# Query and key projection as three reduced-precision products, buffers cleared by ScalarE, and rotated q and k stored in two transfers

### What does this kernel compute?

```python
mod = (_silu(c) @ wmod).reshape(16, 6, 1, -1)
sa, ca, ga, sb, cb, gb = (mod[:, n] for n in range(6))
...
h = _layernorm(x) * (1 + ca) + sa
Q, K, V = (split_heads(h @ W) for W in (Wq, Wk, Wv))
Q, K = _rope(Q), _rope(K)
scores = where(causal, einsum('bhqd,bhkd->bhqk', Q, K) / sqrt(8), -inf)
x = x + ga * ((softmax(scores) @ V merged) @ Wo)
h = _layernorm(x) * (1 + cb) + sb
# comb: each token's two experts' weights, those past the capacity dropped
y = sum over experts e of comb[:, e] * ((silu(h @ g_e) * (h @ u_e)) @ d_e)
x = x + gb * (y + shared experts on h)
```

### What was edited?

- The projections of q and k: the weights and h1 are split into a high and a low part in F32R (weights once, by ScalarE and VectorE; h1 in each batch, by h1_high on ScalarE and h1_low on VectorE), and each product becomes three.
- The clears of the k and v buffers move from GpSimd to ScalarE, which copies a row of zeros; GpSimd writes the ones in v after them. The put of the rows of ones is a stage of its own.
- The rotated q and k are stored in two transfers, the high part and the low part, each as soon as it is made. Each load waits for its part. For the first batch, seven of the 15 loads (the three of q, four of k) are issued by ScalarE (get_first).
- The feed-forward's weights are loaded and split in stages of their own through one buffer; some buffers share memory with others now.
- All stages have new places in the lists.

```diff
 ONCE = {
+    "act": """
+        clear_v.0 -30.31, load_down 4.61, clear_k.2 10.83, clear_v.3 23.55, clear_v.2 25.89,
+        get_first 26.03, clear_v.1 28.87, clear_k.1 29.00, w_load.0 45.73, w_high.0 73.90, w_load.1 112.27,
...
     "pool": """
-        clear_v.3 -16.68, clear_k.2 8.38, clear_v.0 21.22, ones_rows 25.85, clear_late 35.64,
-        mask_rows 38.65, clear_k.1 40.42, feed_constants 42.60, clear_v.1 43.13, own_rows 48.53,
-        clear_v.2 57.61""",
+        feed_constants -11.02, own_rows 10.94, ones_v.0 14.67, ones_rows 18.17, ones_v.2 37.81,
+        mask_rows 39.99, ones_v.3 46.40, ones_v.1 46.94, clear_late 47.26, w_low.0 120.03, w_low.1 128.37,
...
 ATTENTION = {
     "pe": """
-        x_turn 0.00, qk.0 3.34, qk.1 3.98, v 13.28, max.0 22.11, max.1 22.50, max.2 24.07, max.3 24.49,
...
-        on_turn 62.03, wo 64.60""",
+        x_turn 0.00, qk.0 3.36, qk.1 6.24, v 10.03, max.0 28.13, max.1 28.38, max.2 29.00, max.3 30.13,
...
+        on_turn 73.04, wo 74.13""",
     "pool": """
-        rstd 0.00, add 19.38, lo 21.10, late_pool.3 54.43, late_pool.2 55.41, mask.0 56.00, mask.1 56.52,
...
+        rstd 0.00, add 22.38, lo 26.16, late_pool.2 63.19, late_pool.3 63.51, mask.0 66.77, mask.1 69.53,
...
             def put(b):
-                sp.wait_ge(hi_done, b + 1)
-                sp.wait_ge(lo_done, b + 1)
-                sp.dma_start(qk_rows[b], hilo[:, :, :, :].rearrange("p s j q -> p (s j) q").bitcast(F32)
-                             ).then_inc(qk_stored, 16)
+                for s, made, stored in ((0, hi_done, hi_stored), (1, lo_done, lo_stored)):
+                    sp.wait_ge(made, b + 1)
+                    sp.dma_start(qk_rows[b, :, 2 * s:2 * s + 2, :], hilo[:, s, :, :].bitcast(F32)).then_inc(stored, 16)
...
             def get_q(b):
-                sp.wait_ge(qk_stored, 16 * (b + 1))
                 if b >= NQ:
                     sp.wait_ge(exp_scores, NR * (b - NQ + 1))
+                if b == 0:
+                    return
                 for slot, lo in enumerate((0, 0, 1)):
+                    if slot % 2 == 0:
+                        sp.wait_ge(lo_stored if lo else hi_stored, 16 * (b + 1))
                     sp.dma_start(q_all[b % NQ][W * slot:W * slot + W, :, :].bitcast(F32), rows_of(b, lo, 0)
                                  ).then_inc(q_loaded[b % NQ], 16)
...
             def get_k(b):
-                sp.wait_ge(qk_stored, 16 * (b + 1))
...
-                for slot, lo in enumerate((0, 1, 0)):
+                for slot, lo in enumerate((0, 1, 0) if b else (0, 1)):
+                    sp.wait_ge(lo_stored if lo else hi_stored, 16 * (b + 1))
                     for g in range(NG):
...
-                if b < NQ:
-                    put_ones(b)
...
             def lo(b):
                 pool.wait_ge(hi_done, b + 1)
+                if b > 0:
+                    pool.wait_ge(lo_stored, 16 * b)
...
+            def clear_k(_, n):
+                s.activation(k_apart[n][:, :, :, :].rearrange("p a g q -> p (a g) q"),
+                             zeros.unsqueeze(1).to_broadcast([P, NA * NG, S]), ACT.Copy).then_inc(k_clear[n], 1)
...
+            def h1_high(b):
+                act.wait_ge(h1_copied, b + 1)
+                if b > 0:
+                    act.wait_ge(qk_ready, 2 * b)
+                s.activation(h1_hi[:, :], h1T[:, :], ACT.Copy).then_inc(h1_hi_done, 1)
...
+            def get_first(_):
+
+                rows = qk_rows[0].rearrange("(a r) (s j) q -> r a s j q", a=NA, s=2)
+                for slot, lo in enumerate((0, 0, 1)):
+                    act.wait_ge(lo_stored if lo else hi_stored, 16)
+                    s.dma_start(q_all[0][W * slot:W * slot + W, :, :].bitcast(F32), rows[:, :, lo, 0, :]
+                                ).then_inc(q_loaded[0], 16)
+                for g in range(NG):
+                    at = 2 * W + DK * g
+                    s.dma_start(k_apart[0][at:at + DK, :, g, :].bitcast(F32), rows[DK * g:DK * g + DK, :, 0, 1, :]
+                                ).then_inc(k_loaded[0], 16)
...
+            def h1_low(b):
+                dve.wait_ge(h1_hi_done, b + 1)
+                if b > 0:
+                    dve.wait_ge(qk_ready, 2 * b)
+                v.tensor_tensor(h1_lo[:, :], h1T[:, :], h1_hi[:, :].bitcast(F32), ALU.subtract).then_inc(h1_lo_done, 1)
...
+            def split_product(dst, w_hi, w_lo, x_hi, x_lo):
+
+                mm(dst, w_hi, x_hi, start=True, stop=False)
+                mm(dst, w_hi, x_lo, start=False, stop=False)
+                return mm(dst, w_lo, x_hi, start=False, stop=True)
...
             def qk_project(b, j):
                 bank = (ps_b, ps_a)[j]
-                pe.wait_ge(h1_copied, b + 1)
+                pe.wait_ge(h1_lo_done, b + 1)
                 if b == 0:
-                    pe.wait_ge(weights_loaded, 16 * 4)
-                    pe.wait_ge(wturn_ready, 2)
+                    pe.wait_ge(wqk_lo_done, 2)
                 elif j == 0:
                     pe.wait_ge(v_copied, 2 * b)
-                mm(bank[:, 0:S], wqkv_sb[:, D * j:D * j + D], h1T[:, :], start=True, stop=True)
-                mm(bank[:, S:2 * S], wturn_sb[:, D * j:D * j + D], h1T[:, :], start=True, stop=True
-                   ).then_inc(qk_ready, 1)
+                for o in range(2):
+                    w_hi, w_lo = wqk_hi[:, o, D * j:D * j + D], wqk_lo[:, o, D * j:D * j + D]
+                    ins = split_product(bank[:, S * o:S * o + S], w_hi, w_lo, h1_hi[:, :], h1_lo[:, :])
+                ins.then_inc(qk_ready, 1)
```

More of the change, by code:

```diff
@@ L64 @@
-        on_turn 62.03, wo 64.60""",
+        x_turn 0.00, qk.0 3.36, qk.1 6.24, v 10.03, max.0 28.13, max.1 28.38, max.2 29.00, max.3 30.13,
+        max.4 31.21, max.5 32.49, max.6 32.90, max.7 35.12, max.8 35.95, max.9 36.82, max.10 40.52,
+        max.11 40.75, m_turn 44.18, exp.0 49.21, exp.1 49.85, exp.2 51.71, exp.3 52.61, exp.4 53.60,
+        exp.5 55.34, exp.6 57.25, exp.7 58.03, values.0 58.17, exp.8 59.69, exp.9 59.79, values.1 60.45,
+        exp.10 61.11, values.2 62.38, exp.11 63.13, values.3 64.72, values.4 66.30, o_turn 70.12,
@@ L70 @@
+        aexp.6 56.66, aexp.7 56.78, aexp.8 60.27, aexp.9 60.53, aexp.10 60.99, aexp.11 61.83, o_copy 67.23,
+        on_copy 72.45""",
     "dve": """
-        stats 0.00, norm 15.98, rope.0 29.74, rope.1 30.55, dmax.0 48.05, dmax.1 50.32, dmax.2 52.13,
-        dmax.3 52.21, dmax.4 53.46, dmax.5 54.78, dmax.6 55.39, dmax.7 55.40, dmax.8 55.84, dmax.9 56.09,
-        dmax.10 58.82, dmax.11 60.94, neg 61.47, onorm 86.04, gated 92.38""",
+        stats 0.00, norm 13.84, h1_low 17.07, rope.0 24.42, rope.1 28.58, dmax.0 46.11, dmax.1 46.19,
@@ L74 @@
+        dmax.2 47.66, dmax.3 47.71, dmax.4 47.91, dmax.5 48.75, dmax.6 49.71, dmax.7 55.07, dmax.8 56.56,
+        dmax.9 57.52, dmax.10 61.08, dmax.11 61.24, neg 61.40, onorm 89.90, gated 93.68""",
     "pool": """
-        rstd 0.00, add 19.38, lo 21.10, late_pool.3 54.43, late_pool.2 55.41, mask.0 56.00, mask.1 56.52,
-        mask.2 59.60, mask.3 61.35, mask.4 66.63, mask.5 67.49, x1 87.67""",
+        rstd 0.00, add 22.38, lo 26.16, late_pool.2 63.19, late_pool.3 63.51, mask.0 66.77, mask.1 69.53,
@@ L77 @@
+        mask.2 70.64, mask.3 72.62, mask.4 74.75, mask.5 75.20, x1 95.74""",
     "sp": """
-        put 0.00, get_q 0.30, get_k 11.43, get_late 13.80, m_put 30.50""",
+        put 0.00, get_q 0.74, get_k 3.23, get_late 8.93, m_put 25.10""",
 }
@@ L82 @@
     "pe": """
[L83 to L86, removed]
+        x2_turn 276.66, logits 280.20, counts 290.81, comb_turn 295.93, gu.0 303.78, gu.1 303.91,
+        gu.2 308.70, gu.3 311.03, down.0 312.14, down.1 313.07, gu.4 313.46, down.2 314.14, gu.5 314.50,
+        gu.6 317.18, down.3 318.00, gu.7 320.87, gu.8 322.31, down.4 322.85, gu.9 323.76, down.5 326.18,
+        down.6 327.02, down.7 327.13, down.8 327.77, down.9 332.21, y_turn 340.99""",
     "act": """
-        h2 271.92, h2hi 274.31, silu.0 296.03, silu.1 297.57, silu.2 298.45, silu.3 307.75, silu.4 310.19,
-        silu.5 310.42, silu.6 311.55, silu.7 312.36, silu.8 316.19, silu.9 319.01, y_copy 327.27""",
+        h2 277.02, h2hi 287.89, silu.0 304.82, silu.1 305.25, silu.2 307.37, silu.3 312.57, silu.4 314.50,
+        silu.5 315.37, silu.6 315.64, silu.7 318.62, silu.8 319.85, silu.9 325.36, y_copy 333.93""",
     "dve": """
-        stats2 271.87, norm2 287.65, route.0 301.94, route.1 305.37, route.2 312.63, h2lo 317.10,
-        comb_copy 319.02, hid.0 323.59, hid.1 324.21, hid.2 328.83, hid.3 331.46, hid.4 333.23,
-        hid.5 334.70, hid.6 335.99, hid.7 339.14, hid.8 340.17, hid.9 346.18, final 357.36""",
+        stats2 285.93, norm2 292.66, route.0 298.98, route.1 304.76, route.2 313.53, comb_copy 316.52,
+        h2lo 319.84, hid.0 324.82, hid.1 325.87, hid.2 330.48, hid.3 333.34, hid.4 336.73, hid.5 337.48,
+        hid.6 339.02, hid.7 339.75, hid.8 342.36, hid.9 345.99, final 364.86""",
     "pool": """
```

(89 more changed lines are left out.)

72 lines of the change are left out of this document (33 added, 39 removed).

### Where does the old version spend its time?

One profiled execution on the slowest core, in us unless ns is written; L12 is line 12 of the kernel. 1 busy time (PEld: TensorE's weight loads), 2 busy tenths in 40 slices (PEclk: granted clock), 3 DMA queues, 4 the chain that ended last, 5 costly groups with the idle time before them and its releaser, 6 DMA issues.

```text
span 501.0 us, 8898 instructions
## 1 busy us (share of the span) xinstructions
PE 462.8 (92%) x2923; PEld 319.2 (64%) x2953; DVE 347.0 (69%) x786; ACT 242.7 (48%) x464; POOL 366.5 (73%) x400
## 2 busy tenths in 40 slices
PE   3547989999979999999999789999999999999996
PEld 2424756777747777667766547676767676666663
DVE  6768668888858888888778725857576666655431
ACT  1101646787738777668776725242333333333221
POOL 8585767777885889889686885977768686849453
PEclk9857789999989999999999959999999999999999
DMA  7153833243343443333430030131222323141430
GB/s 217 46 132 92 184 82 121 82 123 119 105 147 100 145 119 111 106 96 110 124 104 25 5 154 16 43 127 65 105 82 88 101 92 133 58 148 43 154 98 22
DMA packets 34806, 50.44 MB, mean 101 GB/s; under 512 B 4936, under 2 KB 29544, under 8 KB 33736
## 3 DMA queue, kind: packets, MB, share of 16 engines
q1 hardware_dynamic: 33896, 47.90, 30.2%
q10 hardware_dynamic: 864, 1.97, 1.4%
HBM read 38.30 MB, written 10.63 MB: 98 GB/s over the span
## 4 chain that ended last, share of the span: by engine, by line
PE 81%; DVE 3%; issue 2%; POOL 2%; ACT 1%; ACTq 0%; DVEq 0%; POOLq 0%
PE ps_b L1154 14%; PE ps_o L1060 10%; PE ps_s L1010 10%; PE ps_s L1123 7%; PE ps_s L1125 7%; PE ps_s L1124 7%; PE ps_s L1040 6%; PE ps_s L1008 5%; PE ps_s L1044 4%; PE ps_b L992 1%; PE ps_t L1073 1%; DVE mx L798 1%; PE ps_b L985 1%; PE ps_a L985 1%; PE ps_b L986 1%
## 5 line engine op out<-in xcount | busy, mean ns | idle before, releaser
L798 DVE TENSOR_REDUCE mx<-ps_s 128x2 f32<-128x512 f32 (+1 forms) x192 | 127.0, 686 | 41.3 <-PE ps_s L1010 38.3
L624 ACT ACTIVATE probs<-ps_s 128x512 f32<-128x512 f32 x192 | 112.9, 598 | 30.2 <-PE ps_s L1044 18.6
L934 DVE TENSOR_TENSOR v_ones<-turned,ps_s 128x512 f32<-128x512 f32 x80 | 54.6, 684 | 78.6 <-ACT turned L687 28.5
L524 POOL TENSOR_SCALAR_AFFINE_SELECT probs<-probs 128x512 f32<-128x512 f32 (+1 forms) x96 | 75.3, 796 | 44.9 <-ACT probs L624 44.8
L566 POOL TENSOR_TENSOR v_ones<-v_ones,k_apart 128x512 f32<-128x512 f32 x64 | 84.0, 1324 | 30.3 <-DVE v_ones L934 22.7
L1010 PE MATMUL ps_s<-k_apart,q_all 96*128 96x512 f32 x192 | 104.1, 546 | 0.0
L687 ACT ACTIVATE turned<-ps_s 128x512 f32<-128x512 f32 x80 | 47.8, 599 | 88.5 <-PE ps_s L1125 88.1
L1154 PE MATMUL ps_b<-v_ones,wd_sb 128*128 128x512 f32 x160 | 80.4, 596 | 0.2 <-POOL v_ones L566 0.2
L1008 PE MATMUL ps_s<-mask_q,ident_b 128*128 128x256 bf16 (+1 forms) x162 | 51.7, 319 | 14.3 <-POOL mask_q L447 6.2
L547 POOL TENSOR_TENSOR ex<-euler,ldif 128x32 f32<-128x32 f32 x8 | 43.4, 5431 | 24.7 <-DVE ldif L862 24.7
L1060 PE MATMUL ps_o<-probs,v_ones 128*32 128x128 f32 (+1 forms) x1024 | 57.8, 345 | 0.4 <-POOL probs L524 0.4
(11 more groups left out here) (159 smaller groups left out, 809.3 us busy)
## 6 DMA issues: line engine op xcount, KB each, us to landing
k_apart<-comb_rows SPq DMA_DIRECT2D x8, 2048.0 KB, 7.0
qk_rows<-hilo SPq DMA_DIRECT2D x16, 512.0 KB, 2.8
q_all<-qk_rows SPq DMA_DIRECT2D x48, 128.0 KB, 2.9
k_apart<-qk_rows SPq DMA_DIRECT2D x192, 32.0 KB
k_late<-qk_rows SPq DMA_DIRECT2D x48, 64.0 KB, 2.2
out<-x_all SPq DMA_DIRECT2D x8, 256.0 KB, 2.4
q_all<-mT SPq DMA_DIRECT2D x64, 8.0 KB
gates_ends<-in_wgu ACTq DMA_DIRECT2D x3, 256.0 KB, 3.9
```

The lines of the kernel that those rows point to most:

```text
L524: g.affine_select(out=v, in_=v, compare_op=ALU.is_ge, fill=0.0, base=0, pattern=[[0, NA if u < NG else 2 * NA], [1, P]], channel_multiplie ...
L624: s.activation(probs[u][:, 512 * half:512 * half + 512], ps_s[2 + r % 2][:, :], ACT.Exp, scale=SCALE).then_inc(exp_done, 1)
L798: v.reduce_max(mx[:, 1 if heads == 2 else 0, NG * a + head:NG * a + head + heads], ps_s[r % 2][:, :].rearrange("p (g q) -> p g q", g=heads ...
L934: v.tensor_tensor(hid[(NX * i + k) % NH], silu[k % 2], ps_s[2 * (k % 2) + 1][:, :], ALU.mult).then_inc(hid_ready, 1)
```

### How long did it take before?

| what | value |
|---|---|
| time before, median of 3 runs | 501.04 us (499.69 to 501.99) |
| profiled execution: own time | 502.77 us |
| profiled execution: span | 501.0 us |
| PE busy (matmul) | 462.8 us, 92% |
| PEld busy (weight load) | 319.2 us, 64% |
| DVE (VectorE) busy | 347.0 us, 69% |
| ACT (ScalarE) busy | 242.7 us, 48% |
| POOL (GpSimd) busy | 366.5 us, 73% |
| chain that ended last | PE 81%, DVE 3%, issue 2%, POOL 2%, ACT 1% |
| GpSimd's clear of one k buffer (128x4096) | 3584 ns |
| GpSimd's clear of one v buffer (128x1024) | 952 ns |
| ScalarE's exponent of 128x512 | 598 ns |

### Did it help?

The edit saved 1.4% of the run time.

| | kernel before | changed kernel |
|---|---|---|
| median time | 501.51 us (4 runs) | 493.32 us (4 runs, 492.99 to 494.38) |
| ratio to before | | 0.9861 (95% interval 0.9826 to 0.9895) |
| span of the profiled execution | 501.0 us | 491.8 us |

A forecast was written before the change was run, and what follows sets the result against it. The prediction took TensorE to bound the kernel in the middle of attention. From 501.0 us it subtracted 4.5 us for the product and 3 us at the start, giving 493.5 us, between 486 and 501 us.

The forecast's parts named there:

- The start: Ahead of the first score: early high-part store, seven loads from ScalarE and GpSimd without large clears gain 3 us.
- The product's saving: TensorE in attention: twelve reduced-precision products replace four full-precision ones, about 0.28 us less per batch, 4.5 us over 16 batches.
- I count nothing for them.: Two new h1 splits ahead of the projection: a stage ahead of the scores, on engines with idle time, nothing counted.
- The rival: Attention: new stage order or ScalarE's early clears make TensorE wait 0.7 us more per batch, 504.5 us; slower had chance 0.12.
- keeps its products and its pace: Gated feed-forward after attention: products and pace stay the same, with no gain or loss counted.

### Why was the prediction right, and where it was right for the wrong terms?

- **The main cause.** The time fell by 8.2 us (501.51 to 493.32). With ScalarE's clears as the only change to the kernel before, 6.0 us of it are there: 496.25 us, beside 502.23 us for the kernel before. GpSimd's clears of the k buffers had held up VectorE at the start: an instruction on 16x128 elements took 2.88 us beside the first clear and 0.21 us without one, four table copies took 3.97 us beside the second and 0.63 us without. The making of the first batch's h1 needs both; it starts at 8.77 us with the clears alone moved (8.42 us with the whole change) instead of 13.51 us. In the kernel with the clears alone moved the lead stays: 5.2 us at the first score, 5.9 us at the output of the twelfth batch, 5.3 us at the end of the profiled span. GpSimd being busy was not what held up the first batch: it had been idle for 1.84 us when the input of its first add came.
- **The start was mis-sized, and put down to the wrong thing.** The prediction counted 3 us there, for storing the high part early and for loads issued by ScalarE, and saw in the clears only GpSimd's own time ahead of the mask. In the changed kernel the first score starts 4.4 us earlier. Putting the store back into one transfer moved it by 0.4 us only. With the clears alone, one transfer and all loads issued by SyncE, it starts earlier (28.84 us) than with everything (29.65 us). The step that failed is reading the clears as GpSimd's work alone: the two long VectorE instructions beside them were in the trace of before.
- **The product's saving was sized rightly, and mostly spent.** The prediction took 0.28 us per batch off TensorE, 4.5 us in all. With the full-precision product put back from the second batch on, six batches take 92.38 us instead of 90.64 us: 0.29 us per batch, and 4.5 us in the median time (2.6 us by the ratios). But the middle of the changed kernel is not faster than before, 90.64 us for six batches against 89.93 us, since the new order of stages costs 0.41 us per batch when everything else is as before (92.40 against 89.93 us). From the first score to the last 28 products of attention ahead of the feed-forward the changed kernel gains 1.1 us, not 4.5 us. That the saving would reach the time in full is the second step that failed.
- **"I count nothing for them."** This was said of the two splits of h1, since that way runs ahead of the scores. For the first batch it does not: from h1 made to q and k rotated it is 6.5 us in the changed kernel and 4.6 us with the clears alone, so about 1.9 us of the early start are spent there; VectorE splits the weights and takes the next batch's statistics before it makes the low part of h1. In the middle of the changed kernel the projection does not wait for it. With the stages in the old order it does, 3.3 us in 100 us, and that kernel, with product and two transfers, took 503.49 us, where the clears alone had 496.25 us; how much of that is this wait is not shown.
- **The rival** named was that the new order makes TensorE wait 0.7 us more per batch. It was there, with 0.41 us. Between 150 and 250 us the weight loads that open the score products waited for VectorE's row maxima 3.5 us before, 9.7 us with the new order and the old product, and 9.0 us in the changed kernel. In the middle batches the product paid for most of it.
- **The number** (493.5 us predicted) was right by luck. Of the 9.2 us between the two profiled executions, 4.4 us lie ahead of the first score (3 predicted), 1.1 us between it and the last 28 products of attention ahead of the feed-forward (4.5 predicted), and 3.8 us behind that, in those products and in the feed-forward, where the prediction counted nothing ("keeps its products and its pace"). The gain at the end stands in for the one missing in the middle.

**The gain at the end goes with the new order of stages.** The last 28 products of attention ahead of the feed-forward, four of scores and 24 of values with the same shapes in both, took 5.78 us before, at a granted clock of 0.50, the lower of TensorE's two levels (1.2 GHz), and 3.58 us in the changed kernel at 1.00 (2.4 GHz). In all three kernels with the old order they took 5.5 to 5.8 us, at 0.50 to 0.53, and the feed-forward 203.1 to 203.6 us from its first product to the end; in all five with the new order they took 3.6 to 3.9 us, at 1.00 (in one of them it was 0.50 just ahead), and the feed-forward 202.0 us. So the new order loses in the middle and gains at the end.

The parts are not independent. The new order with all else as before made the kernel 9.3 us slower (510.65 against 501.31 us); there GpSimd's third clear of a k buffer (3.5 us) also stood ahead of the low part of the second batch's q and k, which it does not in the old order, and which moving the clears to ScalarE removes. Taking single parts out of the changed kernel cost 4.5 us (product), 10.0 us (clears, with the same clear in the way) and 5.2 us (two transfers). The clears are the only part that was seen to gain by itself; product and transfers were not tried alone.

What stays open: why one transfer instead of two costs 5.2 us when the first score moves by 0.4 us, and why the clock at the hand-over to the feed-forward goes with the order. From 275 to 290 us TensorE was busy for 11.95 us before, 11.40 us in the changed kernel and 10.19 us with the clears alone, and the stages of that stretch are not the same in the two orders. The lead of the clears alone was there long before it.

### What carries over to other kernels?

Look in the first microseconds for instructions that take many times what their size asks for, and at what the neighbouring engine does in that time: work that is off the path by its own waits can still hold up the engine that is on it. A saving on the busiest engine is real only if the order of stages lets the next engine keep up; measure the order and the saving apart. A sum that comes out right is no proof of its terms: cut both traces at the same events and compare it term by term.

### What did the runs show of the hardware that was not expected?

VectorE's tensor_scalar and copy, with operands in SBUF, stood still beside GpSimd's memset: the tensor_scalar took 2.88 us for 16x128 elements that take 0.21 us alone, and ended 0.08 us after the memset did. The Trainium skill, SBUF — State Buffer, section "Who interferes with whom", says that VectorE and GpSimd share a pair of ports under an exclusive lock, and that a copy or a tensor_scalar in a two-port mode and a GpSimd instruction block one another for the whole instruction; the trace agrees. A copy of 128x512 elements from PSUM did not stand still: it took 0.69 us in the middle of a memset, in the run with the clears back on GpSimd, and 0.69 us with GpSimd idle, in the run with the clears alone moved.

A tensor_tensor with both inputs in SBUF took 0.39 us in the middle of a memset that ran from 10.57 to 14.08 us, in the run with the clears back on GpSimd, and 0.39 us in the changed kernel at the start. The same section of the Trainium skill says that such an instruction contends only with a GpSimd instruction that reads SBUF, not with one that only writes; that agrees too.
